# Other slots for building and products in the first propagation of a graph network

### What does this kernel compute?

```python
def graph_conv(x, W):                       # a propagation
    support = x @ W
    msg = support[src] * edge_weight[:, None]
    return segment_sum(msg, dst, n)

h = maximum(layernorm(x), 0)
x = x + graph_conv(graph_conv(h, W1), W2)   # propagations 1 and 2
h = maximum(layernorm(x), 0)
S = h[src]                                  # edge messages, by relation
msgs = where(rel == r, relu(relu(S @ Wr.T + br) @ Wr.T + br), msgs)
agg = segment_sum(msgs, dst, n)             # propagation 3
gates = agg @ W_ih.T + b_ih + b_hh          # then an LSTM cell, three layers
x = x + mlp(lstm(gates))
```

### Which lines change?

In the first propagation the small groups get 8 slots each for building and for their product in place of 9 (the first building 7 in place of 8), the building of the large groups gets 10 in place of 9, as do the products of the fourth and the fifth group, and the last product starts two slots earlier and has 9 slots in place of 7. Both end in slot 58. The zeroing moves with them.

```diff
-BUILDS = (Building(0, -2, 8, 0, None, 0), Building(0, 6, 9, 1, None, 1), Building(0, 15, 9, 2, None, 0),
-          Building(0, 24, 9, 3, None, 1), Building(0, 33, 9, 4, None, 0), Building(0, 42, 9, 5, None, 1),
+BUILDS = (Building(0, -2, 7, 0, None, 0), Building(0, 5, 8, 1, None, 1), Building(0, 13, 8, 2, None, 0),
+          Building(0, 21, 8, 3, None, 1), Building(0, 29, 10, 4, None, 0), Building(0, 39, 10, 5, None, 1),
...
-CLEARS = (None, (0, 3, 3), (0, 12, 4), (0, 21, 4), (0, 30, 4), (0, 39, 4), (1, 50, 2), (1, 43, 5), (2, 10, 4),
+CLEARS = (None, (0, 2, 3), (0, 10, 4), (0, 18, 4), (0, 26, 4), (0, 36, 4), (1, 50, 2), (1, 43, 5), (2, 10, 4),
...
-PRODUCTS = (Product(0, 6, 9, 0, 0), Product(0, 15, 9, 1, 1), Product(0, 24, 9, 0, 2), Product(0, 33, 9, 1, 3),
-            Product(0, 42, 9, 0, 4), Product(0, 51, 7, 1, 5),
+PRODUCTS = (Product(0, 5, 8, 0, 0), Product(0, 13, 8, 1, 1), Product(0, 21, 8, 0, 2), Product(0, 29, 10, 1, 3),
+            Product(0, 39, 10, 0, 4), Product(0, 49, 9, 1, 5),
```

### What does the profiler show before the change?

One profiled execution on the slowest core, in us unless ns is written; L12 is line 12 of the kernel. 1 busy time (PEld: TensorE's weight loads), 2 busy tenths in 40 slices (PEclk: granted clock), 3 DMA queues, 4 the chain that ended last, 5 costly groups with the idle time before them and its releaser, 6 DMA issues.

```text
span 1088.2 us, 16322 instructions
## 1 busy us (share of the span) xinstructions
PE 938.6 (86%) x5490; PEld 699.8 (64%) x5490; DVE 525.4 (48%) x1693; ACT 271.8 (25%) x610; POOL 793.7 (73%) x834
## 2 busy tenths in 40 slices
PE   0879899899997998999999888798998899878677
PEld 0447677677675777888888665556666567656445
DVE  9757566577623122233323336675645656321222
ACT  6222131212011022333325441131221311111233
POOL 4777777777774777777777777777777777777772
PEclk9889999999999999999999996899999999998899
DMA  8563746644346555674744465333433643333342
GB/s 278 184 211 110 219 120 203 211 119 118 109 117 196 165 161 159 185 218 141 226 123 131 122 206 160 102 113 101 113 114 103 191 141 112 112 116 102 111 121 63
DMA packets 96831, 160.75 MB, mean 148 GB/s; under 512 B 15528, under 2 KB 70503, under 8 KB 96616
## 3 DMA queue, kind: packets, MB, share of 16 engines
q0 software_dynamic: 38592, 105.43, 33.6%
q1 hardware_dynamic: 58151, 54.21, 16.1%
HBM read 132.44 MB, written 27.14 MB: 147 GB/s over the span
## 4 chain that ended last, share of the span: by engine, by line
PE 77%; DVE 10%; issue 7%; ACT 2%; DVEq 1%; DMA 1%; POOL 0%; ACTq 0%; POOLq 0%
PE dense_ps L1922 29%; PE build_ps L1872 13%; PE quad_ps L1644 8%; PE window_ps L1657 4%; PE ps_a L1757 3%; PE ps_a L1707 2%; DVE part L1207 2%; PE ps_b L1757 2%; PE ps_a L1741 2%; PE ps_c L1741 2%; PE ps_c L1730 2%; PE ps_b L1730 2%; PE ps_c L1757 2%; PE ps_a L1767 1%; DVE keyed L1194 1%
## 5 line engine op out<-in xcount | busy, mean ns | idle before, releaser
L783 POOL DMA_INDIRECT rows<-table_messages,msg_idx x332 | 324.6, 978 | 102.5 <-issue 100.0
L783 POOL DMA_INDIRECT rows<-table_hidden,src_idx x236 | 229.1, 971 | 84.4 <-issue 71.0
L783 POOL DMA_INDIRECT rows<-table_mid,src_idx x236 | 227.1, 962 | 86.8 <-issue 69.5
L1922 PE MATMUL dense_ps<-part,front 128*128 128x256 f32 (+1 forms) x1000 | 225.3, 373 | 1.5 <-DVE acc L1227 0.9
L1207 DVE TENSOR_TENSOR part<-build_ps,part 128x300 f32 (+1 forms) x292 | 132.2, 453 | 187.6 <-PE build_ps L1872 168.2
L1872 PE MATMUL build_ps<-keyed,lo_hot 128*128 128x300 f32 (+1 forms) x584 | 198.3, 446 | 19.2 <-DVE part L1207 12.1
L1922 PEld LDWEIGHTS dense_ps<-part,front 128*128 128x128 f32 x1000 | 187.2, 193 | 29.5 <-issue 11.0
L1063 DVE TENSOR_TENSOR acc<-window_ps,acc 128x192 f32 x102 | 35.9, 352 | 289.2 <-PE window_ps L1657 288.9
L1644 PE MATMUL quad_ps<-rows,sel 128*32 128x256 f32 x1608 | 134.8, 404 | 46.5 <-issue 37.7
L1872 PEld LDWEIGHTS build_ps<-keyed,lo_hot 128*128 128x128 f32 x584 | 105.4, 202 | 77.3 <-issue 39.0
L1922 PE MATMUL dense_ps<-part,back 128*128 128x216 f32 (+1 forms) x600 | 129.2, 366 | 3.0 <-DVE acc L1227 3.0
(11 more groups left out here) (246 smaller groups left out, 931.7 us busy)
## 6 DMA issues: line engine op xcount, KB each, us to landing
kept_parts<-part SPq DMA_DIRECT2D x4, 2700.0 KB, 12.4
part<-kept_parts SPq DMA_DIRECT2D x20, 540.0 KB, 7.2
table_messages<-out_rows SPq DMA_DIRECT2D x21, 256.0 KB
rows<-table_messages,msg_idx POOLq DMA_INDIRECT x332
rows<-table_hidden,src_idx POOLq DMA_INDIRECT x236
rows<-table_mid,src_idx POOLq DMA_INDIRECT x236
front<-x SPq DMA_DIRECT2D x5, 640.0 KB, 7.3
table_hidden<-back SPq DMA_DIRECT2D x5, 640.0 KB, 3.4
```

The costliest lines, as they stand in the source:

```text
L783: pool.indirect_dma_start(rows[:, slot, s, :], None, source[:, :], bass.IndirectOffsetOnAxis(ap=index, axis=0))\
L1922: last = nc.tensor.matmul(dense_ps[:, k * WINDOW:k * WINDOW + w], table_rows[:, c, k * P:(k + 1) * P], parts[own.place][:, c, 0:w], start= ...
```

### How fast was the old version?

| what | us |
|---|---|
| median of 3 runs | 1092.89 |
| lowest to highest | 1089.64 to 1093.85 |
| the profiled execution | 1089.97 |
| its span | 1088.2 |
| PE busy | 938.6 (86%) |
| GpSimd (POOL) busy | 793.7 (73%) |
| VectorE (DVE) busy | 525.4 (48%) |
| ScalarE (ACT) busy | 271.8 (25%) |
| the first propagation's gathers | 27.5 to 328.3 |

### Faster or slower?

The kernel needs nearly the same time, 0.34% less.

| | before | changed |
|---|---|---|
| median, us | 1090.34 (20 runs) | 1087.13 (20 runs) |
| lowest to highest, us | 1086.86 to 1094.50 | 1085.24 to 1089.03 |
| span of the profiled execution, us | 1088.2 | 1085.8 |
| last quad of the first propagation multiplied, us | 335.5 | 331.4 |
| first gather of the second propagation, us | 341.20 | 337.06 |

The ratio is 0.9966, with a 95% interval of 0.9954 to 0.9978: faster by 0.34%, or 3.7 us (2.4 to 5.0), outside the noise and under half a per cent. The median of before is 1090.34 us here, in more runs than the three ahead of the prediction.

A forecast was written before the change was run, and what follows sets the result against it. The prediction took GpSimd's gathers as the first propagation's limit, with TensorE second. From 1092.9 us it subtracted 1.3 us won at the stage's end, giving 1091.6 us, range 1086.5 to 1095.5.

The forecast's parts named there:

- no change beyond 0.5%: Whole kernel: time within 0.5% of before, chance 0.79; faster by over 0.5% 0.12, slower by over 0.5% 0.09.
- a gain of 1.3 us: End of first propagation: 1.3 us taken of at most 2.2, from the shorter final slot and the addition's earlier end.
- GpSimd sets the pace, TensorE is second: First propagation: gathers take 5.0 us per slot and set the pace; TensorE, busy 42 to 45 of 48 us, is second.
- The final slot ends 0.7 to 1.1 us sooner: Last product, final slot: 12 to 14 matmuls instead of 16, so it ends some 0.7 to 1.1 us sooner.
- At most 2.2 us can be won, as the last quad's rows land near 333.3 us: First propagation's end: rows land 5 us after the last gather's issue, near 333.3 us; the quad was multiplied at 335.6.
- The waits inside the stage are mostly paid back by slack against the gathers: First propagation: waits of 5.8 us for built parts and 3.0 us for the product's bank mostly cost nothing.
- The strongest way to slower: TensorE falls further behind until four buffers are held, 4 us: Small groups' fuller slots: 5.25 us against 5.0, GpSimd stands; could cost 4 us, 1097 us; over 0.5% slower has chance 0.09.

### Why was the prediction right in direction and its size too small?

**The outcome and its main cause.** The kernel became 0.34% faster, 3.7 us by the ratio, where no change beyond 0.5% and a gain of 1.3 us were forecast. The measured 1087.1 us lies in the stated range, 0.6 us above its lower end. The forecast of 1091.6 us was 4.5 too high: 2.6 us because it started from a median of three runs, 1092.9 us, where 20 runs gave 1090.3, and 1.9 because the gain was taken too small.

The main cause is that the small groups' slots are fuller and the large groups' emptier, so that TensorE does more of its work early. With these slots by size and the old seven-slot last product the kernel took 1087.9 us (ratio 0.9969) against 1087.1 us (0.9966) for the whole change. With the nine-slot last product and the old small groups it took 1091.8 us (1.0010), and with the old sizes drawn one slot ahead 1090.4 us (1.0003).

The quads of the stage are numbered 0 to 58. Before, TensorE worked its way up to the gathers in the small groups' slots (7.8 us behind them at quad 19, 2.7 at quad 33) and was stopped there: it waited 1.9 us for rows at 65 us, and 3.5 and 1.5 us at 74 and 212 us, where they came late beside a 2.7 MB store. The last of these waits set the rest of the stage. The rows of quad 34 came 6.0 us behind the end of their gathers' issue, and behind them lay 123.5 us of work, for quads that GpSimd issues in 122.2; so the last quad was multiplied at 335.5 us, 7.3 us behind its gather, where 1.9 us would have done for its rows. In the changed kernel TensorE is 13.4 us behind the gathers at quad 34 and has no wait for rows from 40 to 319 us; it reaches this quad 7.5 us later than before, but with 111.8 us of work left. It meets the gathers again only at the two quads before the last, and the end is now set by the rows of quad 57 and the 6.0 us of work behind them. The last quad is multiplied at 331.4 us, the next stage's first gather starts at 337.1 instead of 341.2 us, and the rest of the kernel follows.

**"GpSimd sets the pace, TensorE is second": right.** The gathers of the stage end at 328.4 us, and in the kernel before they ended at 328.3; GpSimd waited 1.5 us for TensorE.

**"The final slot ends 0.7 to 1.1 us sooner": right.** From the quad before the last to the last quad it was 6.9 us and is 6.0.

**"At most 2.2 us can be won, as the last quad's rows land near 333.3 us": this step failed.** The forecast took a landing time of 5 us from the start of the next stage, where the fourth gather's issue ended at 346.4 us and its quad was multiplied at 351.6 after a real wait. In mid-stage the rows are used 1.9 to 2.0 us behind the issue: in the changed kernel TensorE waited for a quad whose gathers had been issued by 323.4 us and multiplied it at 325.4; with the last product ended three slots before the end, the last quad came 1.9 us behind its gather, at 329.4. In the kernel before, whose gathers ended at 328.3 us, the rows were therefore there near 330.2 us, and the room was about 5.3 us, not 2.2. The Trainium skill, in "DMA: Bandwidth & Descriptors", section "Anatomy of one DMA — SWDGE (gpsimd) path", puts the fixed part of such a DMA at about 2.0 us, most of it the confirmation of the write; the mid-stage traces are near it with 1.9 to 2.0 us from the end of the issue to the use of the rows, and at a stage's start and beside a store the measured 5 to 6 us decide.

**"The waits inside the stage are mostly paid back by slack against the gathers": incomplete.** The forecast looked at waits for VectorE (5.8 and 3.0 us), which did grow, by 0.9 and 2.0 us. The waits for gathers themselves, 6.9 us, it left out. It also did not ask where TensorE last meets the gathers, and how much work lies behind that point. The 3.3 us by which the quad before the last is earlier were given no term in the sum.

**"The strongest way to slower: TensorE falls further behind until four buffers are held, 4 us": it fell behind, and that was the gain.** Its distance from the gathers grew from 4.7 us at quad 6 to 13.4 at quad 34, less than four buffers' worth, and GpSimd's waits for TensorE grew by 0.9 us only. The distance is what kept it from being stopped by late rows. The danger is real further on: with slots 33 to 48 overfull TensorE was 17.8 us behind, GpSimd waited 6.2 us, and the kernel gained nothing.

**The clock.** In the windows of 65 to 70 and 75 to 80 us the granted clock was 0.66 before; of its two levels, 1.2 and 2.4 GHz, TensorE spent part of the time at the lower. In the changed kernel it was 1.00 there. The Trainium skill, in "TensorE: Matmul & The Clock Gate", "Part 1: The HAM clock gate", says that the throttled state is the default and activity releases it; the trace agrees as far as it goes, with 0.66 around the waits and 1.00 in the same windows where there were none. Ahead of the last wait for rows the low clock did not reach the end: in a second trace of the kernel before, the 12 matmuls at 75 us ran in 2.35 us in place of 4.04, and the last quad was at 335.7 us, as in the first. TensorE then waits the longer for rows, and meets the gathers again at 212 us either way. Behind that last wait it does count: with a clock of 0.71 from 210 to 215 us the quad took 1.05 us in place of 0.64 and the work up to 217.2 us was some 1.6 us slower than the same work at full clock in the changed kernel (5.2 and 3.5 us), and this is part of the 123.5 us. What the gain would be with the waits but without the low clock is not shown.

**What became of the 4.2 us.** They lie within the measured 2.4 to 5.0 us. In the profiled execution 1.6 us were lost near 612 us, in a window with a clock of 0.57; whether other executions lose them is not shown.

### What carries over to other kernels?

Where two engines alternate as the limit, find the last place where the second one waited for the first: what it can do ahead of it is free, and only the work behind it sets the end. An engine that stays some buffers behind the limiting one is not stopped when a transfer lands late, and one that is right behind it is. So fill slots to the pace of the limiting engine, by the size of what each holds, and do it early; an even shift moved the idle time without removing it. And take a landing time from the middle of a stage, by a consumer that really waited, not from the start of one.

### What was not expected of the hardware?

A 2.7 MB store from SBUF to HBM filled the DMA engines (share 0.97 to 1.06, 281 to 358 GB/s) and delayed gathers beside it: a quad whose gathers were issued from 64.0 to 68.7 us was multiplied at 74.4, 5.7 us behind the issue after a wait of 3.5 us, where 1.9 to 2.0 us were measured in mid-stage without one. The same store at 204.6 us put 6.0 us between issue and use. Ending a product three slots early did not pay either: TensorE stood between the last quads, the clock from 325 to 338 us was 0.65 in one trace and 0.63 in a second, and of the 2.0 us by which the last quad came sooner 0.4 us were left at the next stage's first gather.
